# Zero products from a constant, and the scores of 16 heads ahead of the query tail, at the start of a two-layer attention kernel

## What was changed

The zero products of the start read a zero constant that the program's preamble sets, broadcast over the columns, and no longer wait for VectorE's zeros; they are 8 instead of 6. The two zero products between the first key and query products are gone. On TensorE the query tail's product moves behind the scores of groups 0 to 3; on ScalarE its eviction moves behind the exponentials of group 0. The wait for VectorE's zeros, which later zero products still read, stands behind the last score product.

```diff
-WARM_UP, WARM_KEYS, WARM_TURNS, WARM_AFTER_A2 = 6, 2, 4, 10
+WARM_UP, WARM_TURNS, WARM_AFTER_A2 = 8, 4, 10
...
-            pe.wait_ge(zeros_ready, 1)
-            warm(WARM_UP, 0)
+            constant = nc.const_aps.tensor(0.0, [128, TOK])
+            for _ in range(WARM_UP):
+                nc.tensor.matmul(banks[0][:, 0:TOK], constant, constant, start=True, stop=True)
             keys0, queries0 = bank("CK")[:, 0:CTXP], bank("CQ")[:, 0:TOK]
             pe.wait_ge(ld_k0, 16)
             products(keys0, [(wk0[:, 0, 0:MAIN], ctxT[:, 0, :])], True, False)
             pe.wait_ge(ld_q, 16)
             products(queries0, [(wq0[:, 0:MAIN], xT)], True, False)
-            warm(WARM_KEYS, 0)
             pe.wait_ge(ld_k1, 16)
             products(keys0, [(wk0[:, 1, 0:MAIN], ctxT[:, 1, :])], False, True).then_inc(*fills("CK"))
             pe.wait_ge(ld_q_tail, 16)
             products(queries0, [(wq0_tail[:, 0:MAIN], xT_tail)], False, True).then_inc(*fills("CQ"))
-
-            products(bank("CQT")[:, 0:TOK], [(w[:, TAIL:DIM], t) for w, t in ((wq0, xT), (wq0_tail, xT_tail))]).then_inc(*fills("CQT"))
             products(bank("CKT")[:, 0:CTXP], [(wk0[:, c, TAIL:DIM], ctxT[:, c, :]) for c in range(2)]).then_inc(*fills("CKT"))
             pe.wait_ge(*is_drained("CK"))
             pe.wait_ge(*is_drained("CQ"))
             for g in range(GROUPS - 1):
                 scores0(g)
+            products(bank("CQT")[:, 0:TOK], [(w[:, TAIL:DIM], t) for w, t in ((wq0, xT), (wq0_tail, xT_tail))]).then_inc(*fills("CQT"))
             pe.wait_ge(*is_drained("CKT"))
             pe.wait_ge(*is_drained("CQT"))
             scores0(GROUPS - 1)
+            pe.wait_ge(zeros_ready, 1)
             free("CV")
             pe.wait_ge(ld_second, 16)
             products(bank("CV")[0:CTX, 0:DIM], [(ctxT[:, c, 0:CTX], wv0[:, c, :]) for c in range(2)]).then_inc(*fills("CV"))
...
             nc.scalar.activation(q0[:, :], bank("CQ")[:, 0:TOK], ACT.Copy, scale=HD0 ** -0.5).then_inc(*drains("CQ"))
+            exps(0, 0)
             act.wait_ge(*is_filled("CQT"))
             nc.scalar.activation(q0_tail[row_group(3), :], bank("CQT")[row_group(3), 0:TOK], ACT.Copy, scale=HD0 ** -0.5).then_inc(*drains("CQT"))
-            exps(0, 0)
             exps(0, 1)
```

## The computation

```python
# layer L0: cross attention, heads of 8
q = heads(x @ to_q_w); k = heads(ctx @ to_k_w); v = heads(ctx @ to_v_w)
p = softmax(q @ k.T / sqrt(8))
x = merge(p @ v) @ to_out_w + to_out_b + x
# layer L1: heads of 64
n = layer_norm(x, ln1);  x = x + attention(n, n, a1)
n = layer_norm(x, ln2);  x = x + attention(n, ctx, a2)
x = geglu_ff(layer_norm(x, ln3)) + x
```

## Where the time went without the edit

| | |
|---|---|
| time, median of 3 runs | 77.96 us (77.87 to 78.08) |
| profiled execution: time, span | 77.77 us, 76.0 us (cores 75.5 to 76.0) |
| TensorE matmul busy | 68.5 us, 90% of the span |
| VectorE, ScalarE, GpSimd busy | 33.1, 34.4, 15.4 us |
| chain that ended last | TensorE 72%, ScalarE 12%, VectorE 6%, DMA 4% |
| granted TensorE clock | 1.0 on every core |

### Profiler output for the unedited kernel

How to read it: one execution, slowest core, us unless ns; L and a number is a source line. 1 busy time by engine, 2 the same in 40 slices (tenths; PEclk the granted TensorE clock), 3 DMA queues, 4 the chain that set the end, 5 groups by cost and what they waited for, 6 DMA issues and landing times.

```text
span 76.0 us, 1731 instructions; the slowest of 8 cores (75.5 to 76.0 us)
## 1 busy us (share of the span) xinstructions
PE 68.5 (90%) x646; PEld 58.5 (77%) x646; DVE 33.1 (44%) x95; ACT 34.4 (45%) x141; POOL 15.4 (20%) x23
## 2 busy tenths in 40 slices
PE   4999969997979999997899997999989998989970
PEld 4989559976969998565899995998346997978950
DVE  2002897803820367989300065249557000380350
ACT  0602399620041339899037004127998637411700
POOL 7990000000200002559400020000553300020000
PEclk9999999999999999999999999999999999999999
DMA  0988999999899998998700000000000000000001
GB/s 0 250 104 239 262 305 279 314 307 327 249 293 333 295 316 258 255 190 328 234 0 9 0 0 0 0 0 9 0 0 0 0 0 9 0 0 0 0 0 43
DMA packets 6713, 9.89 MB, mean 130 GB/s; under 512 B 721, under 2 KB 5041, under 8 KB 6706
## 3 DMA queue, kind: packets, MB, share of 16 engines
q1 hardware_dynamic: 6512, 9.60, 44.9%
q10 hardware_dynamic: 194, 0.20, 0.9%
HBM read 9.71 MB, written 0.08 MB: 129 GB/s over the span
## 4 chain that ended last, share of the span: by engine, by line
PE 72%; ACT 12%; DVE 6%; DMA 4%; issue 2%; POOL 1%; DVEq 0%
PE bank L251 24%; PE bank L381 13%; ACT probs L562 11%; PE bank L298 7%; PE bank L261 6%; PE bank L330 6%; PE bank L286 4%; DMA first_k<-in_first_k 4%; PE bank L309 3%; PE bank L413 2%; DVE nmax L669 2%; PE bank L393 2%; PE bank L541 2%; DVE ntail L756 2%; PE bank L268 1%
## 5 line engine op out<-in xcount | busy, mean ns | idle before, releaser
L562 ACT ACTIVATE probs<-bank,nmax 128x77 f32<-128x77 f32 (+1 forms) x52 | 17.0, 376 | 4.9 <-DVE nmax L669 4.9
L845 POOL TENSOR_TENSOR probs<-probs,recip 128x512 f32<-128x512 f32 (+1 forms) x10 | 8.6, 869 | 22.2 <-DVE recip L688 22.2
L562 ACT ACTIVATION_READ_ACCUMULATOR probs<-bank,nmax 128x1 f32 x52 | 12.5, 243 | 0.0
L381 PE MATMUL bank<-nT,w 128*128 128x128 f32 x80 | 10.0, 280 | 0.0
L381 PEld LDWEIGHTS bank<-nT,w 128*128 128x128 f32 x80 | 9.2, 192 | 0.5
L298 PE MATMUL bank<-second,probs 128*77 128x128 f32 (+1 forms) x60 | 8.7, 276 | 1.0 <-ACT probs L562 0.6
L298 PEld LDWEIGHTS bank<-second,probs 128*77 128x77 f32 (+1 forms) x60 | 6.9, 146 | 3.4 <-issue 3.1
L261 PE MATMUL bank<-zeros 128*128 128x128 f32 x52 | 8.5, 323 | 1.1 <-DVE zeros L655 1.1
L669 DVE TENSOR_REDUCE nmax<-bank 128x4 f32<-128x308 f32 (+3 forms) x17 | 7.7, 495 | 2.7 <-PE bank L286 2.5
L261 PEld LDWEIGHTS bank<-zeros 128*128 128x128 f32 x52 | 7.9, 234 | 1.1 <-DVE zeros L655 1.1
L849 POOL TENSOR_TENSOR rstd<-ve,half 128x1 f32<-128x1 f32 x3 | 1.7, 551 | 29.0 <-DVE ve L742 29.0
(11 more groups left out here) (102 smaller groups left out, 95.0 us busy)
## 6 DMA issues: line engine op xcount, KB each, us to landing
w<-in_w SPq DMA_DIRECT2D x5, 640.0 KB, 8.2
wo<-in_wo SPq DMA_DIRECT2D x2, 800.0 KB, 12.4
wk<-in_wk SPq DMA_DIRECT2D x2, 640.0 KB, 9.3
wv<-in_wv SPq DMA_DIRECT2D x1, 1280.0 KB, 17.2
w<-in_w SPq DMA_DIRECT2D x1, 400.0 KB, 5.9
second<-in_second SPq DMA_DIRECT2D x1, 384.0 KB, 6.5
first_k<-in_first_k SPq DMA_DIRECT2D x2, 128.0 KB, 3.3
tails_qk<-in_tails SPq DMA_DIRECT2D x4, 64.0 KB, 6.1
```

Source lines behind the costliest of these rows:

```text
L381: return nc.tensor.matmul(dst[:, n * TOK:n * TOK + TOK], w1[:, w, col:col + 128], nT[:, :], start=False, stop=last)
L562: done = nc.scalar.activation(probs[:, g, c], bank("S", a, tile)[:, j * keys:j * keys + keys], ACT.Exp, bias=nmax[:, a, g, first + j:first ...
L845: nc.gpsimd.tensor_tensor(p, p, recip[:, a, g, :].unsqueeze(2).broadcast_to([128, 4, keys]), ALU.mult).then_inc(norm_done, 1)
```

## A guess before measuring

TensorE's order was taken to bound the kernel's start. With 1.5 us lost behind the exponentials, 1.1 us won before them and some overlap, the loss was about 0.25 us: 78.2 us, range 77.4 to 78.9 us.

## On the chip

Run time went up by 5.2%.

The changed kernel took 81.84 us (median of 6 runs, 81.70 to 82.21) against 77.94 us before: ratio 1.0515, 95% interval 1.0495 to 1.0534, so 5% slower. Ratios here compare undisturbed executions only; beside the experiments the kernel before was run again, and its three undisturbed executions took 77.78 to 78.23 us.

A forecast was written before the change was run, and what follows sets the result against it.

The forecast's parts named there:

- the longer way: Behind the first exponentials, query tail eviction, last score product and value product delay the transposes: 1.5 us lost.
- the earlier exponentials: At the kernel's start, first exponentials come 1.1 us sooner; two zero products (0.85 us) and query tail records leave the path.
- the fall of the clock: While ScalarE works, a longer TensorE idle stretch could cost the fast pace and lead above 79 us; not in the sum.
- an overlap: Between the 1.5 us lost and 1.1 us won, some overlap gives part back, leaving a loss of about 0.25 us.
- The loads: At the start, second key block and query tail seem there by about 4.6 us and should hold nothing up.
- The way to the other side: At the start, gapless zero products bring the fast pace earlier, eight to ten records save 0.08 us each: 77.4 us.

## Looking back

### Why the prediction was wrong

The prediction was 78.2 us (77.4 to 78.9), slightly slower; the kernel took 81.84 us, 5.15% slower than before. The direction was right, the size was not.

**The main cause.** The new order leaves TensorE idle for about 1.6 us, from the end of the query tail's product until ScalarE has done four exponentials and the tail's eviction. After it the granted clock fell from 1.00 to 0.50 on four of the eight cores of the profiled execution, on the slowest from just after 10 us to just after 17 us. There the transposes and zero products run at half pace: 1.71 us instead of 0.89 for eight records of zeros. Filling the idle stretch with eight zero products, nothing else changed, kept every mean clock at 0.998 or above and took the time from 81.84 to 79.01 us. So the half clock cost about 2.8 of the 3.9 us; the 1.1 us that are left are the longer way less what the earlier exponentials won, both below. With only the query tail moved, on the kernel before, the time was 82.31 us (on the profiled slowest core a late load and a slow start had a part in it); with only the zero products of the start changed and the query tail in its old place it was 77.81 us, no measurable difference to before.

**The step that failed.** The prediction named the fall of the clock in one clause ("a longer idle stretch of TensorE while ScalarE works could cost the fast pace, and lead above 79 us") but left it out of the sum, at nothing, and the range ended below it. It cost about 2.8 us. The sum itself implied the stretch: TensorE's product of the query tail ends about when the exponentials start (7.70 and 7.56 us on a core that kept its clock), and the next work was placed behind their end. Near that place TensorE's longest idle stretch was about 0.6 us before, so no row showed what 1.6 us would do. Eight cores make it worse: one core that loses its clock is enough to set the time, and at least one did in each of the six runs.

**The longer way behind the exponentials.** Predicted: the last score product, the value product and the first transpose come in a row behind ScalarE's eviction, 1.5 us lost. Measured on that core with its clock intact: from the first exponential to the first transpose 3.02 us (7.56 to 10.58) against 1.48 before, so 1.54 us lost. This step was right.

**The earlier exponentials.** Predicted: 1.1 us sooner, from two zero products less, the query tail moved away, and two more zero products at the start. On the same core they came 1.30 us sooner, and both steps together, 0.24 us later, meet the 0.25 us forecast. That is luck: 1.5 lost against 1.1 won is 0.4, and the forecast came down to 0.25 by an overlap that it priced from no row. No overlap shows on this core (1.54 us is the whole loss); the exponentials came sooner than forecast instead. And it is the gain of one core, where the time is that of the slowest. With the idle stretch filled, the slowest core won only 0.63 us (8.23 against 8.86), since its first products still ran at the slow pace: twelve records in 2.45 us, 0.204 us each, against 1.69 us on the core of the changed kernel that gave the 1.30 us. Order and start together with the clock kept were thus 1.2% slower (interval 0.8 to 1.6%) and not 0.3%.

**The loads.** Predicted: the second key block is there by 4.6 us and holds nothing up. That was read from one core. On the slowest core of the changed kernel its product started only at 5.60 us, when the block had landed, 0.21 us after TensorE was free; with the start alone changed it waited 0.47 us on the slowest core, until 5.86, and 0.95 us on another. Once the two zero products are gone the load can be last, and so taking them away is worth less than their 0.85 us. The load can be late with them too: where only the query tail was moved, one core waited 0.42 us for it.

**The way to the other side**, an earlier fast pace and 77.4 us, was real on some cores: with the start alone changed, the first exponential came at 7.50 us on the core that ended first, at 74.8 us. The slowest core there had it at 8.70 us and ended at 75.9, and the time stayed where it was. The span of 74.8 us by itself shows nothing, as single cores of the kernel before, run beside it, ended at 74.6 us too.

### What to carry to other kernels

When a reordering moves work of TensorE behind another engine, add up the idle stretch that it opens and treat it as a cost of its own: 1.6 us of idling brought a half clock that cost about 2.8 us here, where the longer way on the path cost about 1 us. In the order before, TensorE spent that time on products whose results were not yet needed (the last scores and the value product, hidden behind ScalarE); that was no pure waste, as the clock stayed. On many cores, take the sum from the slowest core, and allow for one core that loses its clock or waits for a late load.

### What the runs showed of the hardware

The same idle stretch did not do the same to all cores. It was 1.58 to 1.62 us on all eight cores of the changed kernel's profiled execution; four kept their clock, four lost it, for stretches of different length. On the slowest, core 3, the fall came as the idle stretch ended; on core 0 it came more than a microsecond after TensorE was at work again (idle until 8.94). Core 0's rows give the stretch, its length, the busy time of PE, PEld, DVE, ACT and POOL, then PEclk (the granted clock), DMA share and GB/s:

```profile
8.00:10.00 2.00, 1.06 (x5) 0.68 (x6) 1.60 (x5) 1.27 (x6) 0.00 (x0) 1.00 0.95 264
10.00:12.00 2.00, 2.00 (x13) 1.82 (x12) 1.27 (x3) 1.57 (x10) 0.00 (x0) 0.70 1.08 333
...
14.00:16.00 2.00, 2.00 (x19) 2.00 (x18) 1.49 (x3) 0.00 (x0) 0.00 (x0) 0.95 0.98 330
```

The trace shows one regularity: the four that fell are cores 0 and 5, where the first products reached the fast pace first (already in the first query product, from 4.36 and 4.58 us), and cores 3 and 7, where they reached it last (the key tail's four records, from 6.62 and 6.03 us, still took 0.70 and 0.91 us, against 0.58 or 0.59 on all others). On the four that kept their clock it came between. Whether that moment decides was not tried and stays open.

Shorter idle stretches did no harm where they occurred: 0.95 us on one core with only the start changed, 1.13 us on one core with only the query tail moved, both with the records behind them at the fast pace.

Only two steady levels were seen, 1.00 and 0.50, that is 2.4 and 1.2 GHz. The Trainium skill, "TensorE: Matmul & The Clock Gate", section "Part 1: The HAM clock gate", names the same two levels, 2.4 GHz when busy and 1.2 GHz when idle; the trace agrees, with 0.11 us a record of zeros at one and 0.21 us at the other.

At the start the granted clock reads 1.00 although the pace is the slow one: two zero products before the change took 0.85 us for four records, 0.21 us each, just as where the clock reads 0.50, and eight records later in the same kernel took 0.89 us, 0.11 us each, under the same reading. So the reading at the start cannot be trusted here, and the pace of equal records is the better witness. The Trainium skill, on the page "TensorE: Matmul & The Clock Gate", section "Seeing it yourself", advises not to trust the single clock events fully. No run here shows a single event that is wrong; what misleads is the reading at the start, 1.00 beside 0.21 us a record.
